# Reordering the shared-bank work of the rotated attention jobs in a four-layer network

## The chip, the cores and the metric

The kernel runs on one core of a Trainium2 chip. TensorE (PE) multiplies matrices, VectorE (DVE), ScalarE (ACT) and GpSimd (POOL) work on tiles, and SyncE (SP) issues transfers to the DMA engines. Each engine runs its own instructions in their written order, and engines wait for each other by semaphores. The metric is the time on the device in microseconds; of runs that are compared, the median counts.

## The reference, cut to what matters

An input of 16 batches with 256 tokens of 128 features passes four layers, each with an attention and a feed-forward part, both with a layer norm ahead and a residual sum behind. The stage that matters here holds two parts that follow each other: the feed-forward part of layer 2, which is a choice of two among four attention experts, and the attention of layer 3, whose queries and keys are rotated.

```python
# L2: for each of 4 experts e
att = jnp.einsum('bqhd,bkhd->bhqk', q, k) * sm_scale      # 16 heads of 8
att = jax.nn.softmax(jnp.where(valid, att, -1e9), axis=-1)
y = jnp.einsum('bhqk,bkhd->bqhd', att, v).reshape(b, s, d) @ wo[e] + bo[e]
out = out + weight[..., None] * y
# L3: rotary attention, 16 heads of 8
q, k = apply_rotary(q), apply_rotary(k)
weights = jax.nn.softmax(jnp.einsum('bhqd,bhkd->bhqk', q, k) * SCALE, axis=-1)
attn = jnp.einsum('bhqk,bhkd->bhqd', weights, v) ... @ out_w + out_b
```

## The kernel before, in words

The network is a row of stages. The stage a2, built by `attention8` with `then` given, runs 80 jobs: 64 for the four experts of each of the 16 batches, and then 16 rotated jobs, one for each batch of layer 3. The same function with `then` absent builds layer 1's attention, a1.

Every engine runs the same pipeline of steps. In step s, job s+1 has its scores computed for the row maxima, jobs s-1 and s have their scores computed again with the maxima subtracted and then the exponential, job s-1 has its probabilities multiplied with the values, job s-2 its output, job s+3 its projections to queries and keys, and job s+5 (rotated jobs alone) the transposes of its normalised tokens. A step goes through 16 heads u = 0 to 15; each head is one `score_pair` on PE (four matmuls, L596 and L603), one maximum on DVE (L831) and one exponential on ACT (L754). Between the heads, at places written out by hand in the `step` functions, stands the other work.

A rotated job needs a second projection to queries and keys, with partner columns ("qk2"); POOL multiplies both projections with tables, adds them (`turn`, L959 and L963), and splits the sum into three bf16 parts (`split`, L976 to L982). The steps that project twice are 61 to 76; the steps that transpose tokens of rotated jobs are 59 to 74.

Three kinds of buffers limit how far engines run ahead. The scores and the shifted scores have three PSUM banks each. All other results of PE share a single bank, `shared`. Its users take turns in the order of the list `misc_uses`: `fill` on PE waits until the user before has been taken out of the bank, and whoever takes it out (a copy on ACT, an operation on DVE) signals that. The users are qk and qk2 (projections, L582 and L583, copied by ACT at L744), o (transposes of the job's attention output, L664, taken by DVE's reciprocal and product at L840 and L842), m (transposes of the negated row maxima, L671, copied by ACT at L772), y (transposes of the divided output, L679, copied at L784), out (the output projection, L686 and L689, added to x by DVE at L859, or by two instructions at L855 for an expert's output), v (projection to values, L589, copied at L778) and n (transposes of a rotated job's tokens, L655, copied to xT by ACT at L810). The probs blocks, `prob_values` (L645), have a bank of their own.

SP's queue goes through three tasks in each step: `stacks` loads job s+2's split parts from the scratch in DRAM (L543, L544 and for rotated jobs L546), once their saving has landed; `max_rows` puts the row maxima beside them (L521), which pair 12 of the step needs; `save` writes job s+3's parts to the scratch (L529, L530). It waits inside each task, so a task that waits holds the next.

Of the kernel before, what the change touches and what calls it, by code (L numbers as in the profile page):

```python
# [12 lines left out]
ACT = mybir.ActivationFunctionType  # L13
# [401 lines left out]
def attention8(nc, m, name, w, weights=1, masked=False, then=None):  # L415
# [7 lines left out]
    plan = Plan(jobs, weights, unroll, first, rounds=(early - (2 if then else 1) * LEAD - first) // unroll, drain=2, early=early)  # L423

    plan.misc_banks = MISC_BANKS
    plan.misc_uses = [("qk", 3), ("qk2", 3), ("o", -2), ("m", 0), ("y", -2), ("out", -2), ("v", 0), ("n", 5)]

    with ExitStack() as ctx:
        sem, sb, begin = stage(nc, m, ctx, name)
# [44 lines left out]
        def of(s, off):  # L474

            return then if s.late(off) else w

        def place(h):

# [22 lines left out]
        def wait_full(engine, s, kind, off):  # L502

            bank, count = s.use(kind, off)
            engine.wait_ge(misc_full[bank], count)
            return shared[bank], misc_taken[bank]
# [59 lines left out]
        def _(pe):  # L566
# [125 lines left out]
            def step(s):  # L692
                for u in range(HEADS):
                    score_pair(s, u)
                    if u == 0 and s.has(3):
                        project_qk(s, "qk", of(s, 3).wq, of(s, 3).wk)
                    if u == 3 and s.has(3) and then and s.late(3):
                        project_qk(s, "qk2", then.wq2, then.wk2)
                    if u == 3 and s.has(-2):
                        turn_output(s)  # L700
                    if u == 3 and s.has(-1):
                        prob_values(s, 0)
                    if u == 4 and s.has(0):
                        turn_max(s)
                    if u == 6 and s.has(-1):
                        prob_values(s, 1)
                    if u == 6 and s.has(-2):
                        turn_y(s)
                    if u == 9 and s.has(-2):
                        project_out(s)  # L710
                    if u == 10 and s.has(-1):
                        prob_values(s, 2)
                    if u == 13 and s.has(0):
                        project_v(s)
                    if u == 14 and s.has(-1):
                        prob_values(s, 3)

                if then and s.has(5) and s.late(5):
                    turn_late(s)
                for g in groups_at.get(s.at, ()):  # L720
                    norm.turn(pe, g)
                if masked and s.at == -3:
                    route.project(pe)
                if masked and s.at == -2:
                    route.count(pe)
# [4 lines left out]
        @block.scalar  # L730
        def _(act):
            def copy_qk(s, kind, which):

                ps, taken = wait_full(act, s, kind, 3)
                late = then is not None and s.late(3)
                if which == 0 and s.known(3, 1):
                    if late and s.at + 3 > early:
                        act.wait_ge(turned_ready, 3 * s.batch(3))
                    else:
                        act.wait_ge(rest_ready, s.n(3))  # L740
                e = s.expert(3)
                for k in range(2):
                    bias = then.rot_bias[:, 2 * which + k:2 * which + k + 1] if late else (w.bq, w.bk)[k][:, e:e + 1]
                    c = act.activation(raw[:, which, k, :], ps[:, k * SEQ:(k + 1) * SEQ], ACT.Identity, bias=bias)  # L744
                c.then_inc(taken, 1)

            def exponential(s, u):
                off, h = shifted_head(u)
                if not s.has(off):
                    return  # L750
                act.wait_ge(shifted_ready, s.n(off, HEADS, h + 1))
                if h % 4 == 0 and s.known(off, 1):
                    act.wait_ge(pv_ready, s.n(off, 4, h // 4 - 3))
                act.activation(probs[:, h, :], psT[shifted_bank(s, u)[0]][:, :], ACT.Exp, scale=of(s, off).exp_scale).then_inc(exp_done, 1)  # L754

            def copy_oT(s, off, half):
                act.wait_ge(pv_ready, s.n(off, 4, 2 * half + 2))
                if s.known(off, 1):
                    wait_taken(act, s, "o", off - 1)
                act.activation(oT[:, half, :], psO[:, half, :], ACT.Copy).then_inc(oT_ready, 1)  # L760

            def late_roots(c):

                tiles = LATE_TILES[c]
                act.wait_ge(late_step, 12 * c + 7)
                act.activation(norm.small[:, 3, tiles], norm.small[:, 6, tiles], ACT.Sqrt).then_inc(late_root, 1)

            def copy_max(s):
                ps, taken = wait_full(act, s, "m", 0)
                if s.known(0, 1):  # L770
                    act.wait_ge(maxrow_ready, s.n(0, 32))
                act.activation(negmaxT[:, :], ps[0:2 * HEADS, 0:P].bitcast(BF16), ACT.Copy).then_inc(taken, 1)  # L772

            def write_values(s):
                ps, taken = wait_full(act, s, "v", 0)
                if s.known(0, 2):
                    act.wait_ge(pv_ready, s.n(0, 4, -4))
                act.activation(heads_of(s.parity(0))[:, :, :, 0:HD], ps[:, 0:2 * D].rearrange("p (t h d) -> p t h d", t=2, d=HD), ACT.Copy).then_inc(taken, 1)  # L778

            def copy_yT(s):  # L780
                ps, taken = wait_full(act, s, "y", -2)
                if s.known(-2, 1):
                    wait_taken(act, s, "out", -3)
                act.activation(yT[:, :], ps[:, 0:SEQ], ACT.Copy).then_inc(taken, 1)  # L784

            def step(s):
                for u in range(HEADS):
                    if u == 1 and s.has(-2):
                        copy_oT(s, -2, 1)
                    if u == 1 and s.has(3):  # L790
                        copy_qk(s, "qk", 0)
                    if u == 4 and s.has(3) and then and s.late(3):
                        copy_qk(s, "qk2", 1)
                    if u == 6 and s.has(0):
                        copy_max(s)
                    if u == 7 and s.has(-1):
                        copy_oT(s, -1, 0)
                    if u == 7 and s.has(-2):
                        copy_yT(s)
                    exponential(s, u)  # L800
                    if u == 7 and then and s.at in STATS_AT:
                        late_roots(STATS_AT.index(s.at))
                    if u == 13 and s.has(0):
                        write_values(s)

                if s.at == -4:
                    norm.root(act)
                if then and s.has(5) and s.late(5):
                    ps, taken = wait_full(act, s, "n", 5)
                    act.activation(m.xT16[:, s.batch(5), :], ps[:, 0:SEQ], ACT.Copy).then_inc(taken, 1)  # L810
                for g in groups_at.get(s.at, ()):
                    norm.keep(act, g)
                if masked and s.at == -3:
                    route.keep_logits(act)
                if masked and s.at == -2:
                    route.keep_mask(act)

            pipeline(act, plan, step)


        @block.vector
        def _(dve):
# [95 lines left out]
            def step(s):  # L918
                for u in range(HEADS):
                    if s.has(1):  # L920
                        maxima(s, u)
                    if then and s.at in STATS_AT:
                        late_statistics(STATS_AT.index(s.at), u)
                    if u == 12 and then and s.has(5) and s.late(5):
                        late_normalise(s)
                    if u == 2 and s.has(-2):
                        normalise(s)
                    if u == 10 and s.has(-2):
                        add_output(s)
                    if u == 15 and s.has(-2) and (s.late(-2) or s.expert(-2) == weights - 1):  # L930
                        output_stats(s)

                if s.at == -4:
                    norm.statistics(dve)
                if masked and s.at == -4:
                    for g in range(GROUPS):
                        norm.normalise(dve, g)
                    route.choose(dve)
                elif not masked:
                    for g in groups_at.get(s.at, ()):  # L940
                        norm.normalise(dve, g)
# [1169 lines left out]
```

## Time and profile before

| | |
|---|---|
| runs | 2354.91, 2360.76, 2358.84 us; median 2358.84 us |
| profiled execution | span 2356.1 us from the first to the last instruction; no own time of it is given beside the span |
| mean granted TensorE clock | 0.946 |
| busy | PE 2100.5 us (89%), DVE 1806.2 us (77%), ACT 1460.9 us (62%), POOL 693.0 us (29%) |
| costliest groups | maxima L831 965.2 us, exponentials L754 830.6 us, score matmuls L596 498.8 and L603 482.4 us, probs blocks L645 413.9 us |

The busy shares are means over stages of different kinds. The sixteen steps that project twice lie between 1890 and 2138 us from the span's start. A timeline lists the instructions of one engine by start, with the idle time ahead of one in brackets and, behind the arrow, what ended it; runs of like instructions are merged.

### The profile page before, as it was taken

How to read it: one execution, taken by the hardware profiler on the slowest of the kernel's cores; microseconds unless marked ns; L12 is line 12 of the kernel's file. 1: busy time of each engine (PE TensorE's matmuls, PEld its weight loads, DVE VectorE, ACT ScalarE, POOL GpSimd, SP SyncE). 2: the span in 40 equal slices, each digit the busy share in tenths (PEclk: the TensorE clock that was granted, in tenths of full speed). 3: DMA queues.
4: the chain of work that ended last, by engine and by line, in shares of the span. 5: the costliest groups of instructions: out<-in, count | busy, mean ns of one | idle time of the engine just before them, and what ended most of it. 6: DMA issues, size and time to landing. Idle time of an engine off the chain costs nothing. (4 is left out here: it accounts for less than half of the span.)

```text
span 2356.1 us, 66550 instructions
## 1 busy us (share of the span) xinstructions
PE 2100.5 (89%) x21573; PEld 1247.3 (53%) x21573; DVE 1806.2 (77%) x4556; ACT 1460.9 (62%) x3730; POOL 693.0 (29%) x1221
## 2 busy tenths in 40 slices
PE   5999999986899896666899999999999988888798
PEld 4777777754455453443445555555555544444355
DVE  7878887745788645775789999999999878776563
ACT  3655565532488723322678888888888877777431
POOL 2111111101344000222343344344433455552110
PEclk9999999998699997776799999999999999999899
DMA  5000000001343000001334434443444333331000
GB/s 162 2 2 2 2 2 2 2 1 36 120 129 123 30 1 1 1 0 53 126 123 127 131 127 128 128 133 126 129 130 131 124 107 105 103 100 56 1 18 19
DMA packets 198397, 167.47 MB, mean 71 GB/s; under 512 B 15445, under 2 KB 178198, under 8 KB 198198
## 3 DMA queue, kind: packets, MB, share of 16 engines
q1 hardware_dynamic: 198198, 164.90, 22.1%
q8 instruction: 114, 1.87, 0.3%
q14 instruction: 85, 0.70, 0.1%
HBM read 85.42 MB, written 77.63 MB: 69 GB/s over the span
## 5 line engine op out<-in xcount | busy, mean ns | idle before, releaser
L831 DVE TENSOR_REDUCE a_rowmax<-a_psS 128x2 f32<-128x512 f32 x1536 | 965.2, 684 | 141.3 <-PE a_psS L596 137.2
L754 ACT ACTIVATE a_probs<-a_psT 128x512 f32<-128x512 f32 x1536 | 830.6, 601 | 228.5 <-PE a_psT L603 228.1
L596 PE MATMUL a_psS<-stackk,stackq 49*128 49x256 bf16 x3072 | 498.8, 279 | 45.2 <-DMA stackq<-a_negmaxT 14.7
L603 PE MATMUL a_psT<-stackq,stackk 51*128 51x256 bf16 x3072 | 482.4, 274 | 2.1 <-ACT a_probs L754 1.9
L645 PE MATMUL a_psO<-a_probs,values 128*32 128x256 f32 x6144 | 413.9, 387 | 1.4 <-ACT a_probs L754 1.4
L596 PEld LDWEIGHTS a_psS<-stackk,stackq 49*128 49x128 bf16 x3072 | 220.8, 95 | 295.2 <-DVE a_rowmax L831 113.8
L645 PEld LDWEIGHTS a_psO<-a_probs,values 128*32 128x32 f32 x6144 | 161.0, 109 | 146.4 <-issue 51.3
L1175 ACT ACTIVATE a_probs<-a_psS,a_negmax 128x256 f32<-128x256 f32 x256 | 121.0, 473 | 183.0 <-DVE a_negmax L1199 183.0
L603 PEld LDWEIGHTS a_psT<-stackq,stackk 51*128 51x128 bf16 x3072 | 217.5, 94 | 19.2 <-ACT a_probs L754 8.1
L1059 POOL TENSOR_TENSOR a_vr<-a_v,a_rsum 128x256 f32<-128x256 f32 x128 | 79.8, 623 | 392.1 <-DVE a_rsum L1260 371.8
L1197 DVE CUSTOM_DVE_ANT_0 a_psS<-a_psS,causal 128x256 f32<-128x256 f32 x256 | 114.8, 448 | 72.1 <-PE a_psS L1081 60.2
L953 POOL COPY a_xcur<-xT 128x256 f32 (+1 forms) x80 | 31.8, 397 | 468.9 <-ACT values L778 372.6
L982 POOL TENSOR_TENSOR a_parts<-a_rest,a_parts 128x512 bf16<-128x512 f32 x96 | 111.2, 1158 | 17.3 <-POOL a_parts L980 17.1
L992 POOL TENSOR_SCALAR a_negmax<-a_rowmax 128x16 bf16<-128x16 f32 x192 | 45.0, 252 | 232.4 <-DVE a_rowmax L831 188.7
L978 POOL TENSOR_TENSOR a_rest<-a_raw,a_parts 128x512 f32<-128x512 f32 x80 | 92.6, 1158 | 14.8 <-POOL a_parts L976 14.8
L1077 PE MATMUL a_psS<-a_qT,a_kT 64*128 64x256 f32 x512 | 90.5, 429 | 5.2 <-DVE a_qT L1208 2.9
L1177 ACT ACTIVATE a_probs<-a_psS,a_negmax 128x128 f32<-128x128 f32 x256 | 93.4, 365 | 0.0
L664 PE MATMUL a_shared<-identity,a_oT 128*128 128x128 f32 x384 | 62.2, 285 | 32.9 <-ACT a_raw L744 29.2
L1412 DVE TENSOR_TENSOR f_hidden<-f_silu,f_up 128x512 f32<-128x512 f32 x48 | 33.0, 687 | 72.9 <-ACT f_silu L1393 72.9
L1393 ACT ACTIVATE f_silu<-f_gate 128x512 f32<-128x512 f32 x48 | 28.7, 597 | 93.9 <-PE f_up L1365 93.9
L1091 PE MATMUL a_psQ<-xT,l_wq 128*64 128x256 f32 x512 | 84.1, 407 | 1.0 <-PEq L154 1.0
L1199 DVE CUSTOM_DVE_ANT_0 a_psS<-a_psS,causal 128x128 f32<-128x128 f32 x256 | 84.8, 331 | 0.0
(305 smaller groups left out, 3907.1 us busy)
## 6 DMA issues: line engine op xcount, KB each, us to landing
a_scratch<-a_parts SPq DMA_DIRECT2D x192, 192.0 KB, 2.4
stackq<-a_scratch SPq DMA_DIRECT2D x192, 192.0 KB
stackk<-a_scratch SPq DMA_DIRECT2D x192, 192.0 KB
a_scratch<-a_parts SPq DMA_DIRECT2D x192, 128.0 KB, 2.3
a_scratch<-a_parts SPq DMA_DIRECT2D x192, 64.0 KB, 1.9
stackq<-a_negmaxT SPq DMA_DIRECT2D x192, 8.0 KB
x<-in_x SPq DMA_DIRECT2D x4, 512.0 KB, 6.2
out<-x SPq DMA_DIRECT2D x8, 256.0 KB, 2.3
```

The lines of the kernel that those rows point to most:

```text
L596: return pe.matmul(psS[score_bank(s, u)[0]][:, t * SEQ:(t + 1) * SEQ], stackq[r:r + MAX_ROW, b, pr, t * P:(t + 1) * P], stackk[r:r + MAX_R ...
L603: return pe.matmul(psT[shifted_bank(s, u)[0]][:, t * SEQ:(t + 1) * SEQ], stackk[r:r + ZERO_ROW, b, pr, t * P:(t + 1) * P], stackq[r:r + ZE ...
L645: mm = pe.matmul(psO[SLOT * j:SLOT * (j + 1), half, :], values[:, s.parity(-1), t, VALUE_AT + SLOT * (8 * i + 4 * half + j) - 9 * i:VALUE_ ...
L754: act.activation(probs[:, h, :], psT[shifted_bank(s, u)[0]][:, :], ACT.Exp, scale=of(s, off).exp_scale).then_inc(exp_done, 1)
L831: dve.tensor_reduce(rowmax[:, s.parity(1), u, :], psS[score_bank(s, u)[0]][:, :].rearrange("p (t k) -> p t k", t=2), AX_X, ALU.max).then_i ...
L978: pool.tensor_tensor(rest[:, :, :], whole, parts[:, :, 0, :], ALU.subtract).then_inc(rest_ready, 1)
L982: pool.tensor_tensor(parts[:, :, 2, :], rest[:, :, :], parts[:, :, 1, :], ALU.subtract).then_inc(parts_ready, 1)
L1077: pe.matmul(psS[a][h][:, 0:SEQ], kT[r, a, 0:P], qT[r, a, :], start=True, stop=True, tile_position=(64 * h, 0), skip_group_check=True)
L1175: act.activation(probs[:, a, h, 0:SEQ], psS[a][h][:, 0:SEQ], ACT.Exp, scale=-1.0, bias=negmax[:, a, 2 * h:2 * h + 1], accum_out=sums[:, a, ...
L1177: act.activation(probs[:, a, h, SEQ:384], psS[a][h][:, SEQ:384], ACT.Exp, scale=-1.0, bias=negmax[:, a, 2 * h + 1:2 * h + 2], accum_out=su ...
L1197: dve.tensor_tensor_reduce(out=psS[a][h][:, 0:SEQ], in0=psS[a][h][:, 0:SEQ], in1=m.causal[:, :], scale=-1.0, scalar=-NEG, op0=ALU.add, op1 ...
L1199: dve.tensor_tensor_reduce(out=psS[a][h][:, SEQ:384], in0=psS[a][h][:, SEQ:384], in1=m.causal[:, 0:P], scale=-1.0, scalar=-NEG, op0=ALU.ad ...
```

## The change

In the steps that project twice, the second projection moves on PE from behind pair 3 to behind pair 5, and its copy on ACT from ahead of exponential 4 to ahead of exponential 7; in `misc_uses` it comes behind m instead of ahead of o. In the same steps the output transposes y move from behind pair 6 to behind pair 8, their copy from ahead of exponential 7 to ahead of exponential 9, the output projection from behind pair 9 to behind pair 11, and the addition on DVE from behind maximum 10 to behind maximum 12. In the steps that transpose tokens of rotated jobs, the transposes move from behind pair 15 to behind the last probs block at pair 14, their copy on ACT from behind the last exponential of the step to ahead of exponential 15, and the normalisation on DVE from behind maximum 12 to behind maximum 8. The number of instructions is the same.

```diff
--- before.py
+++ after.py
@@ -423,7 +423,7 @@
     plan = Plan(jobs, weights, unroll, first, rounds=(early - (2 if then else 1) * LEAD - first) // unroll, drain=2, early=early)
 
     plan.misc_banks = MISC_BANKS
-    plan.misc_uses = [("qk", 3), ("qk2", 3), ("o", -2), ("m", 0), ("y", -2), ("out", -2), ("v", 0), ("n", 5)]
+    plan.misc_uses = [("qk", 3), ("o", -2), ("m", 0), ("qk2", 3), ("y", -2), ("out", -2), ("v", 0), ("n", 5)]
 
     with ExitStack() as ctx:
         sem, sb, begin = stage(nc, m, ctx, name)
@@ -475,6 +475,10 @@
 
             return then if s.late(off) else w
 
+        def two_projections(s):
+
+            return then is not None and s.has(3) and s.late(3)
+
         def place(h):
 
             return h // 4 % 2, 4 * (h // 8) + h % 4
@@ -694,19 +698,19 @@
                     score_pair(s, u)
                     if u == 0 and s.has(3):
                         project_qk(s, "qk", of(s, 3).wq, of(s, 3).wk)
-                    if u == 3 and s.has(3) and then and s.late(3):
-                        project_qk(s, "qk2", then.wq2, then.wk2)
                     if u == 3 and s.has(-2):
                         turn_output(s)
                     if u == 3 and s.has(-1):
                         prob_values(s, 0)
                     if u == 4 and s.has(0):
                         turn_max(s)
+                    if u == 5 and two_projections(s):
+                        project_qk(s, "qk2", then.wq2, then.wk2)
                     if u == 6 and s.has(-1):
                         prob_values(s, 1)
-                    if u == 6 and s.has(-2):
+                    if u == (8 if two_projections(s) else 6) and s.has(-2):
                         turn_y(s)
-                    if u == 9 and s.has(-2):
+                    if u == (11 if two_projections(s) else 9) and s.has(-2):
                         project_out(s)
                     if u == 10 and s.has(-1):
                         prob_values(s, 2)
@@ -714,9 +718,9 @@
                         project_v(s)
                     if u == 14 and s.has(-1):
                         prob_values(s, 3)
-
-                if then and s.has(5) and s.late(5):
-                    turn_late(s)
+                    if u == 14 and then and s.has(5) and s.late(5):
+                        turn_late(s)
+
                 for g in groups_at.get(s.at, ()):
                     norm.turn(pe, g)
                 if masked and s.at == -3:
@@ -789,14 +793,17 @@
                         copy_oT(s, -2, 1)
                     if u == 1 and s.has(3):
                         copy_qk(s, "qk", 0)
-                    if u == 4 and s.has(3) and then and s.late(3):
-                        copy_qk(s, "qk2", 1)
                     if u == 6 and s.has(0):
                         copy_max(s)
+                    if u == 7 and two_projections(s):
+                        copy_qk(s, "qk2", 1)
                     if u == 7 and s.has(-1):
                         copy_oT(s, -1, 0)
-                    if u == 7 and s.has(-2):
+                    if u == (9 if two_projections(s) else 7) and s.has(-2):
                         copy_yT(s)
+                    if u == 15 and then and s.has(5) and s.late(5):
+                        ps, taken = wait_full(act, s, "n", 5)
+                        act.activation(m.xT16[:, s.batch(5), :], ps[:, 0:SEQ], ACT.Copy).then_inc(taken, 1)
                     exponential(s, u)
                     if u == 7 and then and s.at in STATS_AT:
                         late_roots(STATS_AT.index(s.at))
@@ -805,9 +812,6 @@
 
                 if s.at == -4:
                     norm.root(act)
-                if then and s.has(5) and s.late(5):
-                    ps, taken = wait_full(act, s, "n", 5)
-                    act.activation(m.xT16[:, s.batch(5), :], ps[:, 0:SEQ], ACT.Copy).then_inc(taken, 1)
                 for g in groups_at.get(s.at, ()):
                     norm.keep(act, g)
                 if masked and s.at == -3:
@@ -921,11 +925,11 @@
                         maxima(s, u)
                     if then and s.at in STATS_AT:
                         late_statistics(STATS_AT.index(s.at), u)
-                    if u == 12 and then and s.has(5) and s.late(5):
+                    if u == 8 and then and s.has(5) and s.late(5):
                         late_normalise(s)
                     if u == 2 and s.has(-2):
                         normalise(s)
-                    if u == 10 and s.has(-2):
+                    if u == (12 if two_projections(s) else 10) and s.has(-2):
                         add_output(s)
                     if u == 15 and s.has(-2) and (s.late(-2) or s.expert(-2) == weights - 1):
                         output_stats(s)
```

## Rows read from the trace of the kernel before

**Rows 1.** grouped instructions, 1905.69 to 2108.16 (13 rotated steps); tile, count, busy, idle before, releaser

```profile
L664 PE MATMUL a_shared<-identity,a_oT 128*128 128x128 f32 x52 | 8.2, 280 | 14.1 <-ACT a_raw L744 14.1
```

**Rows 2.** timeline of PE in one rotated step: start, length, instruction [idle before, releaser]

```profile
2000.12 0.67 PE L582 MATMUL a_shared<-xT,l_wq 128*128 128x256 f32 x2 [0.39 <-ACT xT L810]
...
2001.15 0.28 PE L596 MATMUL a_psS<-stackk,stackq 49*128 49x256 bf16 x1
...
2002.24 0.67 PE L582 MATMUL a_shared<-xT,l_wq 128*128 128x256 f32 x2 [0.26 <-ACT a_raw L744]
...
2004.43 0.63 PE L664 MATMUL a_shared<-identity,a_oT 128*128 128x128 f32 x4 [1.09 <-ACT a_raw L744]
...
2005.99 0.28 PE L596 MATMUL a_psS<-stackk,stackq 49*128 49x256 bf16 x1
...
2006.31 0.28 PE L671 MATMUL a_shared<-identity_bf,a_negmax 128*32 128x128 bf16 x2
2006.53 0.28 PE L596 MATMUL a_psS<-stackk,stackq 49*128 49x256 bf16 x1
...
2008.07 0.44 PE L679 MATMUL a_shared<-identity,a_y 128*128 128x128 f32 x2
...
2011.96 0.71 PE L589 MATMUL a_shared<-l_wv,xT 128*128 128x128 f32 x4
```

**Rows 3.** windows, one rotated step: length, busy PE, PEld, DVE, ACT, POOL, clock, DMA

```profile
1905.69:1920.97 15.28, 13.55 (x155) 7.40 (x156) 11.95 (x25) 11.54 (x27) 8.49 (x12) 1.00 0.32 101
```

**Rows 4.** timeline of ACT in the step of rows 2

```profile
2001.98 1.57 ACT L754 ACTIVATE a_probs<-a_psT 128x512 f32<-128x512 f32 x3
2003.41 0.87 ACT L744 ACTIVATE a_raw<-a_shared,l_rb 128x256 f32<-128x256 f32 x2
2006.45 1.14 ACT L754 ACTIVATE a_probs<-a_psT 128x512 f32<-128x512 f32 x2 [2.17 <-PE a_psT L603]
2007.48 0.36 ACT L772 ACTIVATE a_negmaxT<-a_shared 32x256 bf16<-32x256 bf16 x1
...
2014.88 0.38 ACT L810 ACTIVATE xT<-a_shared 128x256 f32<-128x256 f32 x1
```

**Rows 5.** timeline of DVE in the same step

```profile
2005.83 2.48 DVE L831 TENSOR_REDUCE a_rowmax<-a_psS 128x2 f32<-128x512 f32 x4
...
2011.27 0.41 DVE L859 TENSOR_TENSOR x<-a_shared,x 128x256 f32<-128x256 f32 x1
```

**Rows 6.** timeline of POOL, the same step and one later

```profile
2001.29 0.29 POOL L1002 TENSOR_SCALAR a_negmax<-a_maxdif 128x32 bf16<-128x32 f32 x1 [0.20 <-POOL a_maxdif L999]
...
2010.45 1.16 POOL L982 TENSOR_TENSOR a_parts<-a_rest,a_parts 128x512 bf16<-128x512 f32 x1 [0.18 <-POOL a_parts L980]
...
2103.21 1.16 POOL L982 TENSOR_TENSOR a_parts<-a_rest,a_parts 128x512 bf16<-128x512 f32 x1 [0.18 <-POOL a_parts L980]
```

**Rows 7.** timeline of SP's DMA queue: issue start, issue length, transfer, count

```profile
2018.16 0.79 SPq L543 DMA_DIRECT2D stackq<-a_scratch  x1
...
2021.23 0.56 SPq L546 DMA_DIRECT2D stackk<-stackk  x1
...
2108.98 0.79 SPq L543 DMA_DIRECT2D stackq<-a_scratch  x1
```

**Rows 8.** timeline of SP's queue in two unrotated steps

```profile
1194.27 0.62 SPq L551 DMA_DIRECT2D stackk<-mask_dram  x1
1195.23 1.34 SPq L521 DMA_DIRECT2D stackq<-a_negmaxT  x2
...
1260.50 1.34 SPq L521 DMA_DIRECT2D stackq<-a_negmaxT  x2
```

**Rows 9.** timeline of PE in the steps of rows 8

```profile
1200.19 0.28 PE L596 MATMUL a_psS<-stackk,stackq 49*128 49x256 bf16 x1 [1.92 <-DMA stackq<-a_negmaxT]
...
1264.18 0.28 PE L596 MATMUL a_psS<-stackk,stackq 49*128 49x256 bf16 x1 [0.18 <-DMA stackq<-a_negmaxT]
```

**Rows 10.** windows, the stretch behind the pair at 1200.19

```profile
1200.00:1204.70 4.70, 4.51 (x40) 1.95 (x40) 2.21 (x4) 2.17 (x5) 0.40 (x1) 0.64 0.30 80
```

## The prediction

> **What bounds the kernel now.** I read four views in this order: the page's busy shares, the grouped instructions of the rotated steps, the timelines of one such step, and the DMA queue's timeline. The page puts TensorE first. The change touches only a2's steps 59 to 76, and in 61 to 76 every step projects twice; so one step is what has to be understood. A rotated step lasts 15.28 us, with PE 13.55, DVE 11.95 and ACT 11.54 us busy [rows 3]. TensorE is the bound, and what it loses is 1.7 us of waits: 0.39 ahead of the first projection (for the copy of the transposed tokens), 0.26 ahead of the second (copy of the first), 1.09 ahead of the output transposes (copy of the second) [rows 2]. The group shows that the last is in every step: 14.1 us over 13 steps [rows 1]. All three come from the one shared bank: its next user waits until ACT or DVE has emptied it. During the 1.09 us everything starves: ACT has nothing for 2.17 us [rows 4].
>
> In start-to-start time, the price of a piece of TensorE work from [rows 2]: first projection 1.03 (2000.12 to 2001.15); o and the first probs block 1.56 (2004.43 to 2005.99); a score pair followed by something else 0.32, m 0.22 (2005.99, 2006.31, 2006.53); a pair alone 0.22, so a probs block 1.00 (two pairs and one block fill 2006.53 to 2008.07). Below, T is the start of a step's first projection.
>
> **What goes.** o no longer follows the second projection. It waits for the copy of the first, and starts where the second projection starts now, T+2.12 [rows 2]. Lost time at o was 2004.43 - 2002.24 - 1.03 = 1.16 us; that goes. The token transposes follow pair 14 and their copy (0.38 us [rows 4]) precedes exponential 15, so the first projection waits about 0.07 instead of 0.39: 0.32 saved. In all -1.48 us a step. The DVE token normalisation four heads earlier is the same two instructions, hidden in DVE's 3.3 us of slack per step; if that cover went it would cost what DVE loses and no more, since nothing on PE waits for it before pair 14.
>
> **What comes, at the second projection.** It now needs the bank after m, hence the copy of the maxima, and that copy stands on ACT behind exponential 5. From pair 4's start to exponential 4 is 0.46 (2005.99 to 2006.45), to the copy 1.03 more (2007.48), the copy 0.36, and 0.15 until TensorE moves (second copy's end 2004.28 to o at 2004.43) [rows 2, 4]: 2.00 us. TensorE's own work from pair 4 is pair 0.32, m 0.22, pair 5 0.32 = 0.86. The wait is 1.14. Queued behind it are pair 6 and everything that feeds DVE and ACT, which drain meanwhile. m itself is not held: POOL has its operand 2001.29 + 0.29, 1.46 after T [rows 6], and DVE frees o's bank 1.40 after o's start (2005.83 [rows 5]), before pair 4 is through. Bounds: 0, if ACT were that far ahead (y, now in that place, loses nothing on it), to 1.6 with one more exponential (0.48, a third of 1.43 [rows 4]) in front. I take 1.14, the order on ACT being fixed.
>
> **At y and pair 10.** ACT resumes with pair 6; exponential 6, then the second copy (0.46 + 0.48 + 0.87 + 0.15 = 1.96) against TensorE's 1.32 + 0.22 + 0.32 = 1.86: 0.1 for y. The copies ahead of exponential 7 hold pair 10 by about 0.2 (estimate from the same ACT rows; 0 to 0.5). One more switch between pairs and other work costs 0.1 (0.32 - 0.22).
>
> **At v.** The bank now passes out, add, v within two heads. The add stands on DVE behind maximum 12. From pair 12's start: 0.42 until its scores can be read (as 0.46 for ACT, a little less), maximum 0.60 (four in 2.48), add 0.41 [rows 5], 0.15 to TensorE = 1.58; TensorE's own pairs 12 and 13 take 0.54. The wait is 1.04, and nothing hides it: today a whole probs block (1.00) lies between add and v. Behind v stand pairs 14 and 15, the last probs block and the token transposes. Bounds: 0 to 1.3 (steps whose output is still an expert's use two instructions). I take 1.04.
>
> Sum per step: +1.14 +0.3 +0.1 +1.04 -1.48 = +1.1, so a step of 16.38. Sixteen steps: +17.6 us.
>
> **The queue that is moved past.** The second copy ends at T+8.5 instead of T+4.16 (2004.28), because its projection starts at T+5.68 and exponential 6 precedes it. POOL needs 7.33 us from that copy to its parts (2004.28 to 2011.61 [rows 4, 6]): parts at T+15.84, still ahead of its next maxima, so POOL itself delays nobody. But SP's order is stacks, maxima rows, save. From parts to the first stack load, the saves and their landing lie between: 6.55 us in one step (2011.61 to 2018.16), 4.61 in another (2104.37 to 2108.98), the ends of fifteen that average 5.2 [rows 6, 7]. The loads take 3.63 to issue [rows 7]. They end at T+24.7, which is 8.3 into the next step, while the maxima are ready for their rows at about 5.8. These rows are needed by pair 12, which TensorE reaches at T+11.7 (v at T+11.84 today, less two pairs' 0.54, less o's 1.16, plus 1.14 and 0.4). From the issue of the rows to the pair that waits for them, the trace shows 3.68 (1260.50 to 1264.18) and 4.96 us (1195.23 to 1200.19); the second was issued 0.34 after a set of stack loads [rows 8, 9]. That is the situation here: 8.3 + 0.34 + 4.96 = 13.6, 1.9 us late. Bounds: 0.1 (4.61 and 3.68) to 3.3 (6.55 and 4.96). I take 1.9. A late step gives SP its time back in the next one, so the mean is half: 0.95 a step, over 15 steps +14 us.
>
> The Trainium skill, "DMA: Bandwidth & Descriptors", section "Anatomy of one DMA", puts the fixed part of a transfer at about 2.0 us (its fit is for transfers issued by GpSimd). By that price the rows would land some 1.6 us earlier than by the 4.96, and the queue term would nearly vanish; the trace's two rows do not agree with it from issue to use.
>
> **Sum.** +17.6 + 14 = +31.6 us against the profiled execution's span of 2356.1; no time around that span is shown. The median of the runs is 2.7 above it, so I add the sum to the median: 2358.8 + 31.6, about 2390 us.
>
> **Rivals.**
> A, forecast: bank waits and late rows, 2390 us. Chance 0.50; range, with the queue term at its bounds, 15 x 0.05 to 15 x 1.65: 2377 to 2401.
> B, the rows are hidden after all, only the bank waits count: 2376 us. For it: most of today's rows come in time. Against: SP is busy until 8.3. Chance 0.18; the skill's price above leads here.
> C, the clock falls too. After the 1.92 us idle ahead of the pair at 1200.19 [rows 9] the granted clock averages 0.64 over the 4.7 us that follow [rows 10], so part of them ran at 1.2 GHz: 4.7 x 0.36 = 1.7 us of work lost. In a late step about 1.9 us of idle before pair 12 would be followed by 1.04 before v. Every second step is late: 8 x 1.7 = +14, 2404 us. Against it: today's 1.09 and 0.26 in one stretch leave the clock at 1.00 [rows 3]. Chance 0.20. The Trainium skill, "TensorE: Matmul & The Clock Gate", section "A second HAM failure mode: psum-queue depth-cycling", says that small idles from cycling through PSUM banks can make the clock oscillate; today's rotated steps do not show that.
> D, the other side: ACT and DVE empty the bank before TensorE arrives, the new waits are nil, and only the -1.48 remains: 16 x 1.48 = 24 us, 2335 us. It would need TensorE to come 1.14 later to the second projection and 1.04 later to v than these rows say; it decides once the new waits together fall below 1.48. Speaking for it: y loses nothing on the maxima copy today. Chance 0.05.
> E, no change: one of the two new waits (about 1.1 each) appears, the other is covered, rows in time; with the small terms that pays back the 1.48: 2359 us. Chance 0.07.
>
> **How the numbers follow.** Within 0.3% is about what a measurement of this kernel can tell from no change. D gives faster, 0.05; E the same, 0.07; A, B and C slower, 0.88. The range runs from B's 2376 to C's 2404, with 3 us at either end for the spread of the runs: 2373 to 2407.
>
> **What would show it.** In a rotated step: o behind the first copy with some 0.3 us of wait; an idle of about 1.1 ahead of the second projection, released by the maxima copy; about 1.0 ahead of v, released by DVE's add; the first projection nearly unheld; steps of 16.4 us, or alternately longer with pair 12 released by the maxima rows' DMA. SP's rows would be issued right behind the stack loads. Steps of 14 us, or an unheld v, make the prediction wrong; a clock below 1.00 in these steps speaks for C.

## The result: slower, by more than forecast

The changed kernel takes 2407.66 us (median of 4 runs, 2407.12 to 2414.85) against 2358.14 us for the kernel before beside it. The ratio is 1.021, 95% interval 1.0189 to 1.023: some 50 us more. Forecast were 2390 us and a range of 2373 to 2407; the direction holds, the size does not.

The page of the changed kernel. TensorE has 22 us more of busy time for the same 21573 matmuls, and its clock row shows 8 in the 34th and 35th slice (1985 to 2105 us), where the kernel before had 9:

```profile
span 2406.0 us, 66550 instructions
...
PE 2122.2 (88%) x21573; PEld 1251.1 (52%) x21573; DVE 1809.1 (75%) x4556; ACT 1466.8 (61%) x3730; POOL 694.2 (29%) x1221
...
PEclk9999999997899997666999999999999998899899
```

The groups of the steps 61 to 75, as in [rows 1] (busy, mean, idle before, releaser):

```profile
L600 PE MATMUL a_psS<-stackk,stackq 49*128 49x256 bf16 x480 | 85.5, 284 | 21.8 <-issue 19.3 <-ACT a_probs L758 2.0
...
L586 PE MATMUL a_shared<-xT,l_wq 128*128 128x256 f32 x61 | 21.7, 438 | 16.1 <-ACT a_negmaxT L776 15.9
...
L593 PE MATMUL a_shared<-l_wv,xT 128*128 128x128 f32 x48 | 11.1, 368 | 10.9 <-DVE x L863 8.7 <-DVE x L859 2.1
...
L668 PE MATMUL a_shared<-identity,a_oT 128*128 128x128 f32 x60 | 9.4, 280 | 3.3 <-ACT a_raw L748 3.3
...
L593 PE MATMUL a_shared<-l_wv,a_xcur 128*128 128x128 f32 x12 | 2.6, 354 | 3.2 <-DVE x L859 3.2
```

The wait at o that cost 14.1 us over 13 steps is down to 3.3 over 15. Two have come instead: 15.9 us at the second projection, for the copy of the maxima, and 10.9 + 3.2 at v, for DVE's addition. A third stands on the score pairs: 19.3 us that the trace puts to "issue", which means that it shows nothing the engine waited for.

A long and a short step on PE, the counterpart of [rows 2]:

```profile
2037.95 0.67 PE L586 MATMUL a_shared<-xT,l_wq 128*128 128x256 f32 x2
...
2040.07 0.63 PE L668 MATMUL a_shared<-identity,a_oT 128*128 128x128 f32 x4 [0.21 <-ACT a_raw L748]
...
2043.63 0.67 PE L586 MATMUL a_shared<-xT,l_wq 128*128 128x256 f32 x2 [1.06 <-ACT a_negmaxT L776]
...
2052.71 0.37 PE L600 MATMUL a_psS<-stackk,stackq 49*128 49x256 bf16 x1 [2.97 <-issue]
...
2054.41 1.22 PE L593 MATMUL a_shared<-l_wv,xT 128*128 128x128 f32 x4 [0.66 <-DVE x L863]
...
2059.22 0.67 PE L586 MATMUL a_shared<-xT,l_wq 128*128 128x256 f32 x2
...
2064.91 0.67 PE L586 MATMUL a_shared<-xT,l_wq 128*128 128x256 f32 x2 [1.06 <-ACT a_negmaxT L776]
...
2072.45 0.71 PE L593 MATMUL a_shared<-l_wv,xT 128*128 128x128 f32 x4 [0.89 <-DVE x L863]
...
2075.42 0.67 PE L586 MATMUL a_shared<-xT,l_wq 128*128 128x256 f32 x2
```

The short step lasts 16.20 us, with 1.06 idle ahead of the second projection and 0.89 ahead of v. The long one lasts 21.27: 1.06 again, 2.97 ahead of pair 12 (2052.71), 0.66 ahead of v, and work that is itself slow; v takes 1.22 instead of 0.71. The windows of the two steps, of a later one (step 73) whose pair 12 waits 1.93, and of the stretch behind pair 12 of the long one (columns as in [rows 3]):

```profile
2037.95:2059.22 21.27, 16.34 (x155) 8.11 (x156) 12.10 (x24) 11.85 (x27) 8.47 (x12) 0.84 0.37 113
2059.22:2075.42 16.20, 14.04 (x157) 7.20 (x156) 12.15 (x24) 11.82 (x27) 8.48 (x12) 1.00 0.15 51
...
2113.58:2131.76 18.18, 14.06 (x155) 7.26 (x156) 12.15 (x24) 11.82 (x27) 8.47 (x12) 1.00 0.35 109
...
2052.70:2059.20 6.50, 5.83 (x42) 2.77 (x43) 2.45 (x5) 2.57 (x6) 1.07 (x1) 0.54 0.40 121
```

From pair 12 to the end of the long step the granted clock averages 0.54, so nearly all of it ran at 1.2 GHz; the short step has 1.00. The step with the wait of 1.93 has 1.00 too, and is longer than a short one by that wait alone (18.18 - 16.20 = 1.98).

SP's queue in the same steps (issue start, issue length):

```profile
2042.73 0.79 SPq L547 DMA_DIRECT2D stackq<-a_scratch  x1
...
2045.80 0.56 SPq L550 DMA_DIRECT2D stackk<-stackk  x1
2046.55 1.32 SPq L525 DMA_DIRECT2D stackq<-a_negmaxT  x2
...
2064.92 1.32 SPq L525 DMA_DIRECT2D stackq<-a_negmaxT  x2
```

In the long step the maxima rows (L525) are issued at 2046.55, right behind the last stack load (2045.80 + 0.56), though the copy of the maxima had ended at about 2043.5; pair 12 uses them at 2052.71, 6.16 us later. In the short step the rows are not held: SP is through with its loads and issues them at 2064.92.

The account of the 49.9 us between the spans (2406.0 - 2356.1). Bank waits: 16 x (16.20 - 15.28) = 14.7. Waits ahead of pair 12: 19.3 in the steps 62 to 75, and 3 more in step 77 (4.38 where the kernel before has 1.32). The remaining 13 us are put to TensorE at half its clock: in the long step shown, 21.27 - 16.20 - 2.97 = 2.1 us.

The last term is what is left over, not a measurement. A check is the stretch from the first projection of step 61 to v of step 78, in the kernel before and in the changed one:

```profile
1890.41:2160.62 270.21, 236.92 (x2734) 128.16 (x2734) 210.16 (x411) 203.63 (x454) 138.19 (x202) 1.00 0.31 100
```

```profile
1886.64:2211.87 325.23, 261.19 (x2735) 132.95 (x2735) 215.05 (x412) 209.37 (x455) 138.08 (x202) 0.92 0.26 83
```

This stretch is 55.0 us longer, with a clock of 0.92 instead of 1.00; the rest of the profiled execution was 5.1 us shorter, and no row here says why. So 18 us rather than 13 are left over in it. About 3 of them lie in step 67, which takes 21.69 us instead of 17.71: ACT loads tables there in both kernels, a pair waits 2.03 for an exponential (the "ACT a_probs" of the group above), and the clock averages 0.83, without a late row.

### The profile page after: what moved, and what is told of

It is laid out like the page before. It is cut to its first block and busy times, and to the rows that moved or that the text cites. A ratio compares the mean times of both kernels' runs of the same rounds, so it can differ in the third digit from the quotient of the medians.

```text
span 2406.0 us, 66550 instructions
## 1 busy us (share of the span) xinstructions
PE 2122.2 (88%) x21573; PEld 1251.1 (52%) x21573; DVE 1809.1 (75%) x4556; ACT 1466.8 (61%) x3730; POOL 694.2 (29%) x1221
## 5 line engine op out<-in xcount | busy, mean ns | idle before, releaser
L600 PE MATMUL a_psS<-stackk,stackq 49*128 49x256 bf16 x3072 | 508.9, 281 | 65.2 <-issue 25.5
L607 PE MATMUL a_psT<-stackq,stackk 51*128 51x256 bf16 x3072 | 492.7, 276 | 2.1 <-ACT a_probs L758 1.9
L649 PE MATMUL a_psO<-a_probs,values 128*32 128x256 f32 x6144 | 419.8, 391 | 1.4 <-ACT a_probs L758 1.4
L986 POOL TENSOR_TENSOR a_parts<-a_rest,a_parts 128x512 bf16<-128x512 f32 x96 | 111.2, 1158 | 17.3 <-POOL a_parts L984 17.3
L982 POOL TENSOR_TENSOR a_rest<-a_raw,a_parts 128x512 f32<-128x512 f32 x80 | 92.8, 1160 | 14.8 <-POOL a_parts L980 14.8
L1145 PE MATMUL a_psX<-l_wo,a_zT 128*64 128x128 f32 x1024 | 77.8, 273 | 2.2 <-ACT a_zT L1187 2.2
```

What stands on the lines that cost most here:

```text
L600: return pe.matmul(psS[score_bank(s, u)[0]][:, t * SEQ:(t + 1) * SEQ], stackq[r:r + MAX_ROW, b, pr, t * P:(t + 1) * P], stackk[r:r + MAX_R ...
L607: return pe.matmul(psT[shifted_bank(s, u)[0]][:, t * SEQ:(t + 1) * SEQ], stackk[r:r + ZERO_ROW, b, pr, t * P:(t + 1) * P], stackq[r:r + ZE ...
L649: mm = pe.matmul(psO[SLOT * j:SLOT * (j + 1), half, :], values[:, s.parity(-1), t, VALUE_AT + SLOT * (8 * i + 4 * half + j) - 9 * i:VALUE_ ...
L982: pool.tensor_tensor(rest[:, :, :], whole, parts[:, :, 0, :], ALU.subtract).then_inc(rest_ready, 1)
L986: pool.tensor_tensor(parts[:, :, 2, :], rest[:, :, :], parts[:, :, 1, :], ALU.subtract).then_inc(parts_ready, 1)
```

## The experiments

Theory Q was that account, with the clock as the rest of the spans. The rivals were that the bank waits make all of it, that the clock costs nothing of its own, or that pair 12 waits for something other than SP's order.

**Rows ahead of the loads** (on the changed kernel, for steps from 62):

```diff
             def step(s):
+                rows_first = then is not None and s.turns is None and s.at >= early - 2
+                if rows_first and s.has(0):
+                    max_rows(s)
                 if s.has(2):
                     stacks(s)
-                if s.has(0):
+                if not rows_first and s.has(0):
                     max_rows(s)
```

> The changed kernel, but from step 62 on SP puts the maxima rows ahead of the stack loads. Theory Q (the +49.5 us are about 14 of bank waits, 21 of maxima rows held behind the stack loads, 14 of TensorE at 1.2 GHz after those waits): every rotated step 16.2 us, no idle ahead of pair 12, clock 1.00, 2372 us (2368 to 2377). Rival R (the bank waits make the loss and pair 12 waits for something else, a score bank or an exponential): the long steps stay, above 2395 us.

Measured: 2383.15 us against 2355.97, ratio 1.0113 (1.0092 to 1.0135). Not quite half of the loss is gone (27 us of 49.5 are left). No pair 12 of a rotated step waits for its rows any more. The time is above the 2372 expected, and PE shows why (the pairs at 2040.56, 2057.77 and 2178.22 are pair 0 of a step):

```profile
2040.56 0.28 PE L603 MATMUL a_psS<-stackk,stackq 49*128 49x256 bf16 x1 [1.28 <-DMA stackk<-stackk]
...
2054.13 0.71 PE L596 MATMUL a_shared<-l_wv,xT 128*128 128x128 f32 x4 [0.89 <-DVE x L866]
...
2057.77 0.28 PE L603 MATMUL a_psS<-stackk,stackq 49*128 49x256 bf16 x1 [0.91 <-DMA stackk<-stackk]
...
2178.22 0.39 PE L603 MATMUL a_psS<-stackk,stackq 49*128 49x256 bf16 x1 [4.95 <-DMA stackk<-stackk]
```

```profile
2029.02 1.35 SPq L525 DMA_DIRECT2D stackq<-a_negmaxT  x2
2030.63 0.77 SPq L547 DMA_DIRECT2D stackq<-a_scratch  x1
...
2033.67 0.58 SPq L550 DMA_DIRECT2D stackk<-stackk  x1
```

Now the stack loads themselves are late: issued up to 2034.25, they hold pair 0 at 2040.56, 6.3 us later. The page of this run has 13.4 us of such waits ahead of score pairs; with some 15 of bank waits that is about the loss that is left. It seems that the parts come too late for SP's three tasks to fit into a step, whichever goes first. Against rival R: with the bank waits unchanged (0.89 ahead of v) the waits at pair 12 are gone. The clock from the first projection of step 61 to v of step 78:

```profile
1884.93:2189.01 304.08, 251.38 (x2734) 128.24 (x2734) 215.81 (x412) 210.50 (x455) 138.22 (x202) 0.97 0.28 88
```

It is 0.97 instead of 0.92, though not the 1.00 expected: step 67, with its table loads, still has 0.84, for one.

**Filler work ahead of pair 12** (on the changed kernel):

```diff
                     if s.known(1, 1) or u >= back:
                         pe.wait_ge(max_done, s.n(1, HEADS, u + 1 - back))
+                    if u == 12 and then and s.turns is None and s.at >= early - 2:
+                        for k in range(10):
+                            scores_part(s, u, k % 2)
```

> The changed kernel, with 10 more matmuls of scores that are thrown away (1.07 us) ahead of pair 12's wait for its rows in steps 62 to 76: TensorE is kept at work during the wait, the queue order stays. Theory Q: the rows are still late, the clock falls less often, and the 1.07 us lie inside the wait; the waits at pair 12 average 1.3 us a step and the half-clock share goes: about 2395 us (2388 to 2400). Rival (the clock is no cost of its own, the time is all waits): the extra work adds 15 x 1.07 in the short steps' half and saves nothing: 2415 us or more.

Measured: 2401.89 us against 2355.97, ratio 1.0202 (1.0182 to 1.0222). Above theory Q's range (to 2400) and below the rival's 2415, and not told apart from the change by its time (1.021). The windows of two steps in a row say more:

```profile
2091.75:2109.04 17.29, 15.08 (x165) 8.07 (x166) 12.15 (x24) 11.82 (x27) 8.47 (x12) 1.00 0.28 90
2109.04:2126.33 17.29, 15.08 (x165) 8.15 (x166) 12.15 (x24) 11.82 (x27) 8.48 (x12) 1.00 0.30 93
```

From step 71 to 75 the alternation is gone: the steps last 17.55, three times 17.29 (a short step's 16.20 and the filler's 1.07 make 17.27), and 16.83, at a clock of 1.00 in the two shown and without a wait shown at pair 12. The changed kernel's pair of steps has a mean of (21.27 + 16.20) / 2 = 18.7. So even steps of 17.3 give SP enough time, and they are 1.4 us cheaper than the alternation; half of the long step's 2.1 us of slow clock would be 1.05 of that. Earlier steps still fell into long ones of about 20 us: steps 62, 65 and 69, where only 0.55 to 0.90 us of idle are left ahead of pair 12, have clocks of 0.86, 0.92 and 0.91. There the filler shortened the waits but did not keep the clock up. So it does not settle the clock's price by itself.

**The token part alone** (on the kernel before: transposes behind pair 14's probs block, copy ahead of exponential 15, normalisation at head 8):

```diff
+                    if u == 14 and then and s.has(5) and s.late(5):
+                        turn_late(s)
... (the lines taken out here, and the copy on ACT, left out)
-                    if u == 12 and then and s.has(5) and s.late(5):
+                    if u == 8 and then and s.has(5) and s.late(5):
                         late_normalise(s)
```

> The kernel before with one part of the change: the token transposes ahead of pair 15, their copy ahead of exponential 15, their normalisation at head 8. Theory Q: the first projection's idle of 0.39 shrinks to about 0.1, 16 x 0.3 = -5 us: 2353 us. Rival: the copy ahead of exponential 15 delays the scores by as much, no change (2358 us).

Measured: 2350.27 us against 2355.97, ratio 0.9977 (0.9965 to 0.9988): faster, by the 5 us expected. The trace shows less of it. The wait of 0.39 ahead of the first projection is gone, but v comes 12.14 us behind that projection (2043.26 - 2031.12) instead of 11.84, so the steps last 15.11 instead of 15.28, and 15.29 as long as the outputs are an expert's. From the first projection of step 61 to v of step 78 this run takes 268.99 us against 270.21. So this part is a gain, but 0.3 us a step is not what made it, and the rest of the 5.7 us is not accounted for.

**The output part alone** (on the kernel before: y at 8, its copy at 9, out at 11, addition at 12):

```diff
... (y and its copy left out)
-                    if u == 9 and s.has(-2):
+                    if u == (11 if two_projections(s) else 9) and s.has(-2):
                         project_out(s)
...
-                    if u == 10 and s.has(-2):
+                    if u == (12 if two_projections(s) else 10) and s.has(-2):
                         add_output(s)
```

> The kernel before with one part of the change: output transposes behind pair 8, output projection behind pair 11, their copy ahead of exponential 9 and the addition behind maximum 12; the second projection stays behind pair 3. Theory Q: v waits 1.0 us for the addition in each of 16 steps and nothing else changes, the parts are as early as before, so no late rows and no fall of the clock: +16 us, 2374 us. Rival (the wait at v is what the clock falls on): the clock falls here too, 2385 us or more.

Measured: 2381.44 us against 2355.97, ratio 1.0113 (1.0088 to 1.0137), +25 where 16 was expected. DVE and PE ahead of v:

```profile
2055.63 0.69 DVE L835 TENSOR_REDUCE a_rowmax<-a_psS 128x2 f32<-128x512 f32 x1 [0.29 <-PE a_psS L600]
2056.24 0.59 DVE L914 TENSOR_SCALAR a_xn<-x,a_small 128x128 f32<-128x128 f32 x2
2056.75 0.42 DVE L863 TENSOR_TENSOR x<-a_shared,x 128x256 f32<-128x256 f32 x1
```

```profile
2057.22 0.71 PE L593 MATMUL a_shared<-l_wv,xT 128*128 128x128 f32 x4 [1.40 <-DVE x L863]
```

The token normalisation (L914, 0.59 us) stands at head 12 as well here, and the addition (L863) comes behind it: v waits 1.40. My expectation had not followed DVE's order at that head. An undisturbed step lasts 16.93 us (2023.35 to 2040.29 and on to 2057.22, v to v), 1.65 more than today's 15.28. And behind that wait the clock falls at times. The windows from v to the next first projection, in three steps (columns as in [rows 3]):

```profile
2040.29:2043.73 3.44, 3.05 (x34) 1.50 (x35) 2.28 (x6) 1.97 (x5) 0.06 (x1) 1.00 0.51 153
2057.22:2061.85 4.63, 4.57 (x35) 1.82 (x35) 2.34 (x6) 1.93 (x4) 0.17 (x1) 0.63 0.42 121
2109.20:2114.17 4.97, 4.57 (x34) 1.97 (x35) 2.29 (x6) 2.01 (x5) 0.00 (x0) 0.66 0.40 120
```

Behind nine waits of 1.40 to 1.43 at v the granted clock was 1.00 seven times; twice it averaged 0.63 and 0.66, and the stretch lasted 1.2 and 1.5 us longer. Of five waits of 1.59 in the steps whose output is an expert's, one was followed by such a stretch (0.65 from 1900.54 to 1905.35). What tells these from the others, no row here shows.

**Tokens and output together:**

> The kernel before with the token part and the output part of the change; only the second projection stays behind pair 3. The output part alone gave +25, more than the forecast +16; its trace shows the addition behind DVE's token normalisation, which stood at the same head 12. Theory Q: with the normalisation at head 8 the wait at v is 0.9 instead of 1.4 and the tokens give their 5 back: +25 - 7 - 5 = +13, and less half-clock time, about 2367 us. Rival (the output part costs its 25 for another reason): 2375 us or more.

The edits are those of the two before. Measured: 2371.44 us against 2359.35, ratio 1.0063 (1.004 to 1.0086), +12 for the +13 of theory Q's sum. Between two first projections lie 16.23 us, and v waits 1.13:

```profile
2020.53 0.67 PE L586 MATMUL a_shared<-xT,l_wq 128*128 128x256 f32 x2
...
2033.79 0.71 PE L593 MATMUL a_shared<-l_wv,xT 128*128 128x128 f32 x4 [1.13 <-DVE x L863]
...
2036.76 0.46 PE L586 MATMUL a_shared<-xT,l_wq 128*128 128x256 f32 x1
```

Against 15.11 us for a step with the tokens alone that is +1.1, all of it the wait for the addition.

**The second projection alone** (on the kernel before):

```diff
-    plan.misc_uses = [("qk", 3), ("qk2", 3), ("o", -2), ("m", 0), ...
+    plan.misc_uses = [("qk", 3), ("o", -2), ("m", 0), ("qk2", 3), ...
...
+                    if u == 5 and two_projections(s):
+                        project_qk(s, "qk2", then.wq2, then.wk2)
... (its old place, and its copy on ACT, left out)
```

> The kernel before with one part of the change: second projection behind pair 5, its copy ahead of exponential 7, its turn at the bank behind m; y, out, the addition and the token transposes stay. Theory Q: the wait at o (1.1) is traded for one at the second projection (1.1) and y waits some 0.6 for the second copy; v does not wait; the parts come as late as in the changed kernel, so the maxima rows are late in every second step and the clock falls behind some of these waits: 10 + about 30, near 2395 us (2385 to 2405). Rival (the clock falls only where the wait at pair 12 is followed by the wait at v): the rows are late all the same, but the half-clock time is gone: 2385 us or less.

Measured: 2397.76 us against 2359.35, ratio 1.0158 (1.0133 to 1.0184), +38 us. With the +12 of the tokens and the output that makes the whole change's +50.

```profile
2040.33 0.67 PE L586 MATMUL a_shared<-xT,l_wq 128*128 128x256 f32 x2 [1.06 <-ACT a_negmaxT L776]
...
2043.29 0.41 PE L683 MATMUL a_shared<-identity,a_y 128*128 128x128 f32 x2 [0.54 <-ACT a_raw L748]
...
2048.90 0.27 PE L600 MATMUL a_psS<-stackk,stackq 49*128 49x256 bf16 x1 [2.12 <-issue]
```

The waits are those expected: 1.06 ahead of the second projection, 0.54 ahead of y, and 2.12 ahead of pair 12 in the step shown. v has no wait, and the half-clock stretches are there all the same: from 2087.30 to 2093.30, behind a wait of 4.00 at pair 12, the clock averages 0.63. So this part alone makes the late rows, and the wait at v is not needed for the clock to fall.

**The stack loads held** (on the kernel before, steps 62 to 75):

```diff
                 b = s.quarter(2)
+                if then and s.turns is None and early - 2 <= s.at < early + 12:
+                    wait_taken_alone(sp, s, "m", 0, sp_passed)
                 wait_alone(sp, parts_saved, ...
```

> The kernel before, but in steps 62 to 75 SP holds the stack loads until the maxima have been copied, so that the maxima rows are issued behind them; nothing else is changed, the bank's order is the old one. Theory Q (a row held behind the stack loads by SP's order is late at pair 12, and TensorE's clock falls behind such a wait): the rows are issued at T+12.0 and used 5.5 later, 6.2 us late in each of 14 steps, +87 us, and about 2 us of half clock in each, +28: about 2470 us. Rival 1 (the falls of the clock are the bank waits' doing): +87, 2445 us. Rival 2 (pair 12 does not hang on the order in SP): 2358 us.

Measured: 2476.07 us against 2359.35, ratio 1.0496 (1.0465 to 1.0527): +117 us, where theory Q gave +115. SP, PE, and the windows of the step and of the stretch behind pair 12:

```profile
2010.79 0.56 SPq L548 DMA_DIRECT2D stackk<-stackk  x1
2011.54 1.32 SPq L521 DMA_DIRECT2D stackq<-a_negmaxT  x2
```

```profile
2017.61 0.37 PE L598 MATMUL a_psS<-stackk,stackq 49*128 49x256 bf16 x1 [6.46 <-issue]
```

```profile
1999.68:2023.93 24.25, 16.31 (x156) 8.25 (x156) 12.23 (x24) 12.14 (x27) 8.49 (x13) 0.79 0.22 67
...
2018.00:2024.00 6.00, 5.86 (x42) 2.47 (x37) 3.71 (x9) 3.20 (x7) 0.24 (x2) 0.54 0.04 13
```

The rows are issued 0.19 us behind the last load and used 6.07 later. Pair 12 waits 6.46, and then the clock averages 0.54. The step lasts 24.25 instead of 15.28: 8.97 us more, 6.46 of them the wait, which leaves 2.5 for the slow stretch. The fourteen steps together take 332.77 us instead of 216.82 (62 to 75, from first projection to first projection): 116 us more, of which the waits at pair 12 make 81.4, so 34.5 are left beside them. Theory Q had 87 and 28; its sum was nearer than its parts. Only what SP waits for ahead of its loads was changed, so a row that stands behind late loads is enough for both costs.

**A version that covers the waits** (the token part, and on the kernel before, in the steps that project twice: o behind the first probs block, DVE's division at head 3, m at head 6, its copy at head 7; the second projection stays behind pair 3):

```diff
-                    if u == 3 and s.has(-2):
+                    if u == 3 and s.has(-2) and not two_projections(s):
                         turn_output(s)
                     if u == 3 and s.has(-1):
                         prob_values(s, 0)
-                    if u == 4 and s.has(0):
+                    if u == 3 and s.has(-2) and two_projections(s):
+                        turn_output(s)
+                    if u == (6 if two_projections(s) else 4) and s.has(0):
                         turn_max(s)
... (the token part, DVE's division and the copy of m left out)
```

> The kernel before with the token transposes moved as in the change and, in the steps that project twice, other work put into the waits instead of moving the second projection: the output transposes behind the first probs block, DVE's division behind maximum 3, the maxima's transposes behind pair 6 and their copy ahead of exponential 7. Theory Q (waits at the shared bank are worth what covers them, and the second copy must stay early): o's wait falls from 1.1 to 0.2, 0.4 comes back at m and y, the tokens give 0.3: about -1.0 a step, 2342 us. Rival (the bank's chain sets the step whatever lies between): no more than the tokens' -5: 2351 us.

Measured: 2351.6 us against 2359.35, ratio 0.9971 (0.9957 to 0.9986). Faster than both kernels, but hardly more than the tokens alone (0.9977), and the rival's 2351 us, not the 2342 of theory Q.

```profile
1960.63 0.67 PE L586 MATMUL a_shared<-xT,l_wq 128*128 128x256 f32 x2
...
1966.57 0.22 PE L675 MATMUL a_shared<-identity_bf,a_negmax 128*32 128x128 bf16 x1 [0.24 <-DVE a_y L848]
...
1967.92 0.41 PE L683 MATMUL a_shared<-identity,a_y 128*128 128x128 f32 x2 [0.21 <-ACT a_negmaxT L778]
...
1971.68 0.27 PE L600 MATMUL a_psS<-stackk,stackq 49*128 49x256 bf16 x1 [0.28 <-DVE a_rowmax L837]
...
1975.42 0.67 PE L586 MATMUL a_shared<-xT,l_wq 128*128 128x256 f32 x2
```

o has no wait left, m and y have 0.24 and 0.21 as reckoned; y comes 7.29 after the first projection instead of 7.95 [rows 2]. Yet the step is 14.8 to 15.0, not 14.3: pairs now wait for DVE's maxima (0.28 at 1971.68). A likely reading, which no run here tests, is that the maxima that DVE could not do while o was pending are still to be done, and that PE, now earlier, meets them.

## Why the prediction was wrong

- **What bounds it, and where:** right. TensorE's waits at the shared bank in the sixteen steps, the rest of the kernel unchanged.
- **What goes:** right at o (idle 1.09 to 0.2) and at the first projection (0.39 to none shown). But the 0.32 saved there did not all reach the step: with the token part alone it is 15.11 for 15.28.
- **What comes at the bank:** right in place and size: 1.06 measured for 1.14 at the second projection, 0.94 mean (14.1 over 15) for 1.04 at v. The step came out at 16.20 for 16.38, so this term was 14.7 us for 17.6 (16.38 in step 61, whose output is an expert's). The experiments with one part each show both waits on their own.
- **The queue that is moved past:** right in mechanism, too small in size. SP's rows are held behind the late stack loads, and every second step pays, as forecast. But "I take 1.9", a mean of 0.95 a step and +14 us, met 1.9 to 4.0 in the seven late steps of 62 to 75, 19.3 us in all, and 22 with step 77, which was not in the sum. The chain up to the rows came out nearly as reckoned: in the long step shown the second copy ends at T+8.50 and the parts at T+15.82, and the rows are issued at T+8.60, where 8.3 + 0.34 had been put. The term that was mis-sized is the time from the rows' issue to the pair that uses them, taken as 4.96 from [rows 8, 9]. In the seven late steps it is 5.4 to 6.2, with the rows issued about 0.2 us behind the last load.
- **The step that failed:** the clock was left out of the sum and made a rival, C, with a chance of 0.20. Yet the one event from which the 4.96 was taken, the pair at 1200.19, is also the one behind which [rows 10] show a clock of 0.64. Taking that wait into the forecast meant taking its consequence too. The runs showed 13 us as the rest between the spans, and up to 18 in the stretch itself, step 67 included. The held loads show the two together on the kernel before, where none of the change's bank waits exist: 81.4 us of wait and 34.5 beside it over fourteen steps. C's 2404 us is within 0.2% of the result, in part by luck: its bank term was 3 us too large and its queue term 8 too small.
- **The range:** it ended at 2407, which is C's 2404 and 3 us for the spread of the runs, without the longer lateness; the result lies beyond it by less than 1 us.
- **What the Trainium skill says of the two:** the Trainium skill, "DMA: Bandwidth & Descriptors", section "Anatomy of one DMA", has a fixed 2.0 us for a transfer that GpSimd issues. By that price, taken for SP's rows, rival B would have held. The trace does not agree: from issue to use the rows took 5.4 to 6.2 us here behind other loads, so the measurement decides. The Trainium skill, "TensorE: Matmul & The Clock Gate", section "A second HAM failure mode: psum-queue depth-cycling", lets frequent small idles of TensorE lower the clock. The trace agrees with it only in part: the short steps, with idles of 1.06 and 0.89 each, kept 1.00.

Not settled: how the clock's 13 to 18 us divide over the steps. They are what is left of the account, and the filler was meant to take them out alone, but it changed the rhythm of the steps as well. Nor is it settled which waits bring the clock down. The length of a wait alone does not tell: in the changed kernel the clock fell behind waits of 2.04 to 3.98 at pair 12 and not behind the 1.93 of step 73, while the 1.92 of [rows 9] had a clock of 0.64 behind it; the version that covers the waits kept 1.00 behind one of 2.10 (2065.00 to 2068.52); and with the output part alone it fell behind two of nine waits of 1.4 at v.

## What to carry to other kernels

Before a step is moved later, follow its result through every queue up to the place that needs it; here 4.3 us more on one copy (T+4.16 to T+8.50) went through POOL's chain and SP's order into a wait two engines away. A single buffer that passes from user to user costs a wait wherever no other work of the same length lies between two users, so moving one user moves the wait and does not remove it. And when a row of the trace is used as the price of a wait, everything that the row shows behind that wait belongs in the sum.

## What was not expected of the hardware

- Small transfers (8 KB rows) issued 0.2 us behind the stack loads (four of 192 KB and one more) were in use 5.4 to 6.2 us after their issue began, in the seven late steps, against 3.7 to 4.4 with some 3 us between, in the unrotated steps of the kernel before that wait for them. With the rows issued first, the loads behind them were in use about 6 us after their own last issue. Perhaps the rows come only when the loads ahead of them have come; no run here shows it.
- TensorE at 1.2 GHz ran the sixteen matmuls of a probs block in 1.94 us instead of 1.07 and v in 1.22 instead of 0.71, and stayed at that level for most of 6.5 us behind a 2.97 us wait, against 4.7 us at a mean of 0.64 behind the 1.92 us wait of [rows 9].
